# An attention block on one core: launches, a variance and the last image's end put elsewhere

### What does this kernel compute?

```python
x_tok = transpose(x)                                   # 16 x 1024 x 256
res = layernorm(x_tok, norm_w, norm_b)
q, k, v = (einsum('bsc,hcd->bshd', res, W) + b for each of Q, K, V)
attn = softmax(einsum('bshd,bthd->bhst', q, k) / sqrt(256), axis=-1)
o = einsum('bhst,bthd->bshd', attn, v)
o = einsum('bshd,hdc->bsc', o, O_W) + O_b + x_tok
m = layernorm(o, ln2_w, ln2_b)
out = gelu(m @ W1.T + b1) @ W2.T + b2 + o              # back to 16 x 256 x 32 x 32
```

### What was edited?

In the tables of the schedule the second launch of slot 15 goes to slot 8, the join and transposition for the first group of heads go from slot 29 to slot 30, slot 29's second launch goes behind the slot's last scores, VAR1_0 is read one exponential later, and the second half's square sum goes from slot 13 to slot 16. The 17th step becomes straight code of its own: the last residual is loaded into x1 two images ahead, means and variances come from two full matmuls each without GpSimd's pair sums, the Gelu table is loaded by a small activation ahead of its use, and Gelu runs in two halves.

```diff
-    29: ["NM0"], 30: ["W2_2"], 31: ["W2_3"],
+    30: ["W2_2", "NM0"], 31: ["W2_3"],
 }
-TWO_LAUNCHES = (0, 2, 5, 7, 13, 15, 18, 21, 24, 27, 29)
-FIRST_TWO_LAUNCHES = (0, 2, 4, 5, 6, 7, 8, 10, 13, 15, 18, 21, 24, 27, 29)
+TWO_LAUNCHES = (0, 2, 5, 7, 8, 13, 18, 21, 24, 27, 29)
+FIRST_TWO_LAUNCHES = (0, 2, 4, 5, 6, 7, 8, 10, 13, 18, 21, 24, 27, 29)
+SECOND_AT_END = {29}
...
-READ_AFTER = {"VAR1_0": 2, "QK5": 2, "QK6": 3}
+READ_AFTER = {"QK5": 2, "QK6": 3}
...
-             12: [("square", 2, 0)], 13: [("square", 2, 1)]}
+             12: [("square", 2, 0)], 16: [("square", 2, 1)]}
...
-JOINS = {13: 1, 29: 0}
+JOINS = {13: 1, 30: 0}
+
+TAIL = ["SUM3", "O0", "O1", "O2", "MEAN2_0", "O3", "MEAN2_1", "VAR2_0", "VAR2_1"] + [
+    f"{w}_{i}" for w in ("W1", "W2") for i in range(4)]
...
-    AHEAD = LAUNCHES_0 + 3 + len([t for t in TWO_LAUNCHES if t >= 29])
+    AHEAD = LAUNCHES_0 + 2 + len([t for t in TWO_LAUNCHES if t >= 30]) + 1
...
             def step(b, par):            # SyncE
-                if has(b, "mlp"):
+                if has(b, "mlp") and b < B:
                     at_least(sp, out_stored, 16 * HALVES * (b - 1))
                     sp.dma_start(y[:], img[b - 1]).then_inc(y_loaded, 16)
...
+                if b == B - 2:
+                    sp.wait_ge(z1_ready, z1_count(B - 3, HALVES - 1))
+                    sp.dma_start(x1[:], img[B - 1]).then_inc(last_loaded, 16)
...
+            read_aux("SUM3", B, B % 2)   # ScalarE, the last image's end
+            inverse_sum(B, UNITS - 1, B - 1)
+            for h in range(HALVES):
+                square_half(B, 2, h)
+            for h in range(HALVES):
+                inverse_deviation(B, 2, h)
+            nc.scalar.activation(nb[:, 0:1], eps[:, 0:1], ACT.Gelu)
+            for h in range(HALVES):
+                wait_used(act, *[aux(B, f"W1_{2 * h + k}") for k in range(KB)])
+                nc.scalar.activation(hidden[:, :, half[h]], hidden[:, :, half[h]], ACT.Gelu).then_inc(last_gelu, 1)
...
+            copy_pv(B - 1, UNITS - 1)    # VectorE; O, MEAN2 and W2 read and write x1 in place of y
+            divide(B, B - 1, UNITS - 1)
+            for task in ("O0", "O1", "O2", "MEAN2_0", "O3", "MEAN2_1"):
+                read_aux(task, B)
+            for h in range(HALVES):
+                normalise(B, 2, h)
+            for task in TAIL[TAIL.index("W1_0"):]:
+                read_aux(task, B)
...
                 elif task.startswith(("MEAN", "VAR")):     # TensorE
...
+                    if b == B:
+                        if kind == "mean":
+                            wait_used(pe, *[aux(b, f"O{2 * h + k}") for k in range(KB)])
+                        else:
+                            pe.wait_ge(squared, norms(b, which, h))
+                        src = x1 if kind == "mean" else hidden
+                        for k in range(KB):
+                            last = mm(dst, mean_ones[:], src[:, k, half[h]], k == 0, k == KB - 1)
+                        last.then_inc(aux_ready[bank], 1)
+                        return
...
-                    pe.wait_ge(gelu_ready, n + 1)
+                    if b == B:
+                        pe.wait_ge(last_gelu, i // 2 + 1)
+                    else:
+                        pe.wait_ge(gelu_ready, n + 1)
...
-                    for n, i in launches[1:]:
-                        scores_for_max(n, n % 2, i)
+                    if s not in SECOND_AT_END:
+                        for n, i in launches[1:]:
+                            scores_for_max(n, n % 2, i)
                     if has(b, "attend"):
                         scores_for_exp(b, s, 3)
+                    if s in SECOND_AT_END:
+                        for n, i in launches[1:]:
+                            scores_for_max(n, n % 2, i)
...
+            for s in (0, 1):             # TensorE
+                late_times_v(B, B % 2, s)
+            for task in TAIL:
+                aux_task(task, B, image_of(task, B))
```

More of the change, by code:

```diff
@@ L142, in tasks @@
     def tasks(b):
+        if b == B:
+            return TAIL
         return [t for s in range(SLOTS) for t in slot_tasks(b, s)]
@@ L153, in build @@
     assert SLOTS + len(TWO_LAUNCHES) == LAUNCHES
-    assert [slot_launches(b, s)[0] for b in (0, 1) for s in (13, 29)] == [(1, 0), (1, LAUNCHES_0), (2, 0), (2, LAUNCHES_0)]
+    assert slot_launches(0, 13)[0] == (1, 0) and slot_launches(1, 13)[0] == (2, 0)
+    assert slot_launches(0, 29)[-1] == (1, LAUNCHES_0) and slot_launches(1, 29)[-1] == (2, LAUNCHES_0)
     assert slot_launches(1, 0) == [(1, AHEAD), (1, AHEAD + 1)]
@@ L262, in build @@
         gelu_ready = sem("gelu_ready")
+        last_loaded = sem("last_loaded")
+        last_gelu = sem("last_gelu")
         img = x.rearrange("b (k p) h w -> b p k (h w)", p=P)
@@ L388, in store_half @@
                 wait_used(sp, aux(b, f"W2_{2 * h + KB - 1}"))
-                sp.dma_start(img_out[b - 1][:, :, half[h]], y[:, :, half[h]]).then_inc(out_stored, 16)
+                sp.dma_start(img_out[b - 1][:, :, half[h]], (x1 if b == B else y)[:, :, half[h]]).then_inc(out_stored, 16)
             load_image(0, None)
@@ L425, in _ @@
             step(0, 0)
-            for b in range(1, B + 1):
+            for b in range(1, B):
                 step(b, b % 2)
+            step(B, B % 2)
             sp.wait_ge(out_stored, 16 * HALVES * B)
@@ L605, in _ @@
             step(0, 0)
-            for b in range(1, B + 1):
+            for b in range(1, B):
                 step(b, b % 2)
+            read_aux("SUM3", B, B % 2)
[8 more added lines that the diff above has]
+                nc.scalar.activation(hidden[:, :, half[h]], hidden[:, :, half[h]], ACT.Gelu).then_inc(last_gelu, 1)
         @block.vector
@@ L666, in divide, with add_to_y @@
                 nc.vector.tensor_tensor(part, part, aux_ps[:, sums[0], :], ALU.mult).then_inc(aux_used[sums[0]], 1)
-            def add_to_y(i, bias, made):
+            def add_to_y(i, bias, made, to):
                 k, h = i % 2, i // 2
                 wait_product(dve, made)
-                nc.vector.scalar_tensor_tensor(y[:, k, half[h]], aux_ps[:, made[0], :], bias[:, k:k + 1], y[:, k, half[h]],
+                nc.vector.scalar_tensor_tensor(to[:, k, half[h]], aux_ps[:, made[0], :], bias[:, k:k + 1], to[:, k, half[h]],
                                                ALU.add, ALU.add).then_inc(aux_used[made[0]], 1)
@@ L685, in read_aux @@
                 elif task.startswith("O"):
-                    if task == "O0":
+                    if task == "O0" and b < B:
                         dve.wait_ge(y_loaded, 16 * b)
-                    add_to_y(int(task[1:]), bo, made)
+                    elif task == "O0":
+                        dve.wait_ge(last_loaded, 16)
+                    add_to_y(int(task[1:]), bo, made, x1 if b == B else y)
                 elif task.startswith("W2"):
-                    add_to_y(int(task[3:]), bb2, made)
+                    add_to_y(int(task[3:]), bb2, made, x1 if b == B else y)
                 elif task.startswith("W1"):
@@ L696, in read_aux @@
                 elif task.startswith("MEAN2"):
-                    centre(y, z2, int(task[-1]), made)
+                    centre(x1 if b == B else y, z2, int(task[-1]), made)
                 elif task.startswith("QK"):
@@ L779, in _ @@
             step(0, 0)
-            for b in range(1, B + 1):
+            for b in range(1, B):
                 step(b, b % 2)
+            copy_pv(B - 1, UNITS - 1)
[6 more added lines that the diff above has]
+                read_aux(task, B)
         @block.tensor
@@ L979, in _ @@
             step(0, 0)
-            for b in range(1, B + 1):
+            for b in range(1, B):
                 step(b, b % 2)
+            for s in (0, 1):
+                late_times_v(B, B % 2, s)
+            for task in TAIL:
+                aux_task(task, B, image_of(task, B))
 _PRE = "L0_conv_"
```

### Where does the old version spend its time?

How to read it: one execution, slowest core, us unless ns; L and a number is a source line. 1 busy time by engine, 2 the same in 40 slices (tenths; PEclk the granted TensorE clock), 3 DMA queues, 4 the chain that set the end, 5 groups by cost and what they waited for, 6 DMA issues and landing times. The chain is left out here.

```text
span 2326.4 us, 32504 instructions
## 1 busy us (share of the span) xinstructions
PE 2179.3 (94%) x12240; PEld 733.6 (32%) x12240; DVE 1733.4 (75%) x1520; ACT 1534.5 (66%) x2613; POOL 1844.1 (79%) x557
## 2 busy tenths in 40 slices
PE   6788999999999999999999999999999999998987
PEld 3322333333333333323333333333333333232222
DVE  7767777777778777777777777777777777776644
ACT  3356676767667676766767677676767767666662
POOL 2277988979798898979879897987989798787810
PEclk8779999999999999999999999999999999999999
DMA  4101112111121211112111111211111121101101
GB/s 104 32 6 41 46 46 64 31 52 46 28 64 46 61 29 41 50 41 64 46 54 30 42 49 46 64 46 49 34 37 55 46 64 27 47 19 37 55 1 54
DMA packets 65737, 104.64 MB, mean 45 GB/s; under 512 B 23856, under 2 KB 24624, under 8 KB 65584
## 3 DMA queue, kind: packets, MB, share of 16 engines
q1 hardware_dynamic: 65584, 102.57, 15.6%
HBM read 35.14 MB, written 16.78 MB: 22 GB/s over the span
## 5 line engine op out<-in xcount | busy, mean ns | idle before, releaser
L560 ACT ACTIVATE expo<-scores_t 128x512 f32<-128x512 f32 x2048 | 1152.6, 597 | 572.2 <-PE scores_t L787 561.0
L642 DVE TENSOR_REDUCE maxima<-scores_q 128x3 f32<-128x1536 f32 (+1 forms) x688 | 1200.1, 1744 | 370.9 <-PE scores_q L787 368.4
L361 POOL TENSOR_TENSOR exp_sum<-exp_sum,expo 128x2048 f32<-128x2048 f32 x294 | 1332.6, 4533 | 47.1 <-ACT expo L560 12.8
L787 PE MATMUL scores_t<-q_stack,k_stack 97*128 97x512 f16 x2048 | 715.3, 388 | 63.3 <-ACT expo L560 53.2
L787 PE MATMUL pv<-expo,v_tok 128*32 128x512 f32 x4096 | 550.5, 610 | 0.0
L361 POOL TENSOR_TENSOR exp_sum<-expo 128x2048 f32<-128x2048 f32 x62 | 281.4, 4539 | 282.6 <-PE aux_ps L787 247.8
L787 PEld LDWEIGHTS scores_t<-q_stack,k_stack 97*128 97x128 f16 x2048 | 185.1, 96 | 740.5 <-ACT expo L560 563.8
L787 PE MATMUL scores_q<-k_hi,q_hi 32*128 32x512 f16 x2048 | 272.9, 389 | 50.0 <-DVE maxima L642 42.0
L787 PEld LDWEIGHTS scores_q<-k_hi,q_hi 32*128 32x128 f16 x2048 | 71.5, 91 | 400.7 <-issue 342.4
L787 PE MATMUL aux_ps<-pair_sum,mean_ones 128*128 128x256 f32 x512 | 145.0, 390 | 17.3 <-POOL pair_sum L347 16.6
L787 PE MATMUL aux_ps<-hidden,w2t 128*128 128x512 f32 x256 | 132.7, 605 | 4.2 <-ACT hidden L565 4.2
(11 more groups left out here) (93 smaller groups left out, 1855.7 us busy)
## 6 DMA issues: line engine op xcount, KB each, us to landing
x<-in_x_dram SPq DMA_DIRECT2D x16, 1024.0 KB, 4.9
q_stack<-q_hi SPq DMA_DIRECT2D x256, 64.0 KB, 2.0
k_stack<-k_hi SPq DMA_DIRECT2D x256, 64.0 KB, 2.0
y<-in_x_dram SPq DMA_DIRECT2D x16, 1024.0 KB, 4.8
out_dram<-y SPq DMA_DIRECT2D x32, 512.0 KB, 2.8
k_stack<-k_lo SPq DMA_DIRECT2D x128, 64.0 KB, 2.0
q_stack<-q_lo SPq DMA_DIRECT2D x128, 64.0 KB, 2.0
expo<-in_L_conv_W_dram SPq DMA_DIRECT2D x2, 256.0 KB, 3.1
```

The source lines that it names most:

```text
L361: add(exp_sum[:], first, expo[:, t % RING], ALU.add).then_inc(tiles_added, 1)
L560: nc.scalar.activation(expo[:, s % RING, j, :], scores_t[:, (COL_TILES * s + j) % BANKS_T, :], ACT.Exp, scale=SCALE).then_inc(exp_ready, 1)
L642: nc.vector.tensor_reduce(maxima[:, of[0]:of[-1] + 1], scores_q[:, 0:len(of), :], AX.X, ALU.max).then_inc(max_ready, 1)
L787: return nc.tensor.matmul(dst, lhs, rhs, start=start, stop=stop, skip_group_check=True)
```

### How long did it take before?

| | |
|---|---|
| median of 3 runs | 2328.24 us |
| profiled execution: its own time | 2328.34 us |
| profiled execution: span | 2326.4 us |
| TensorE (PE) busy | 2179.3 us, 94% |
| VectorE (DVE) busy | 1733.4 us, 75% |
| ScalarE (ACT) busy | 1534.5 us, 66% |
| GpSimd (POOL) busy | 1844.1 us, 79% |
| GpSimd's sum of two halves, pair_sum | 1285 ns each on y |
| reduction of three score tiles, maxima | 1744 ns each |

### What did the forecast say?

TensorE was taken as the bound between opening and end, the end as a chain through all engines. From 2328.2 us, 9 us for the steady part and 7 us for the end came off: 2312 us, range 2299 to 2323.5 us.

### What happened to the run time?

About level: a run takes 0.39% less time than it did.

The changed kernel takes 2318.73 us (median of 6 runs, 2317.94 to 2321.68) against 2327.73 us before on the same chip: a ratio of 0.9961, 95% interval 0.9950 to 0.9971, 9 us less. The profiled execution took 2318.78 us, its span 2316.8 us against 2326.4 us.

The account below looks back on a forecast made before the run.

Parts of the forecast that it names:

- the steady part: Between opening and end: moving launches wins back only TensorE's waits, 0.6 us an image over 14 images, about 9 us.
- the end: Last chain through all engines: idle 4.21 us goes and W2 gets 3 us shorter, together about 7 us.
- No gain up to W1: In the end: W1 would begin and end where it does now, despite early residual and statistics by TensorE.
- The forecast of 1.7 us for such a product: In the end: each of four statistics products of two full matmuls takes 1.7 us, from three in 5.42 us.
- The pause of 4.21 us: Behind W1: with the Gelu table loaded ahead and halves overlapping W1's last products, TensorE's idle 4.21 us goes.
- W2 was forecast at 6.9 us: In the end: without the pause the four W2 products take 4 x 1.72 = 6.9 us, not 9.95, 3 us less.
- slot 29, on which I counted: One image's waits there, 0.60 us for maxima and 0.47 us for exponentials, where the second launch goes behind the last scores.
- What I named as a possibility and gave no price: Steady part: the launch moved from slot 15 to slot 8 may open a new wait; no size given.
- VAR1_0 read later: Steady part: reading the first variance one exponential later may shorten other waits; no size of its own.
- The way it could have ended slower: Next image's first-half shift lands late, holding TensorE 1.3 us in 15 images: 2341 us; slower by over 0.2% at 0.08.

### Why was the prediction right in direction and too large?

The forecast was 16 us less, 9 from the steady part and 7 from the end; measured were 9 us less, 3 and 6 to 7. The end came out as forecast, the steady part at a third. That the whole gain equals the 9 us forecast for the steady part alone is chance.

**The main cause.** The end gives most of it. With the new end alone the kernel took 0.9974 of the time before, 6 us less, and in its trace the stretch from the last attention division to the end shrank from 42.7 to 36.1 us. Inside that stretch it is Gelu alone: with Gelu back in one piece behind all W1 products and its table loaded there, everything else of the change kept, the stretch was 43.1 us against 36.0 us. How these 7.1 us divide between the table loaded ahead and the two halves is less sure. In one execution with the table ahead and Gelu still whole the stretch was 39.3 us, which would give the table 3.8 us and the halves 3.2 us. But 2.6 us of the table's share came from a granted clock that stayed up behind a pause of 2.96 us, and in that execution the clock also stayed up behind a wait of 3.42 us where it fell in the traces of the seven other kernels. Only the load itself, 1.28 us, is surely the table's.

**The end, step by step.** "No gain up to W1" was right: from the division to the last W1 result it took 24.6 us before and 25.2 us after, 0.6 us worse. The residual loaded early and GpSimd's sums taken away are real removals (the addition had waited 2.80 us for its DMA, each sum took 1.26 us), but the full matmuls took them back: the second half's mean began 10.6 us behind the division against 10.3 us, and its product took 1.96 us against 1.10 us. The forecast of 1.7 us for such a product came from three that ran in 5.42 us; that is 1.8 us each, and 1.72 us is the distance at which their results follow each other. The pause of 4.21 us was forecast to go and went; W2 was forecast at 6.9 us and took 7.03 us. The 3 us in W2 come from the granted clock. Before, behind the pause of 4.21 us, it was 0.50 up to 2318 us, the lower of its two levels (1.2 GHz of 2.4). The window shows it (us, busy time and count of each engine, granted clock of TensorE, DMA share, GB/s):

```profile
2312.00:2318.00 6.00, 5.55 (x7) 2.48 (x8) 0.75 (x1) 1.59 (x2) 0.00 (x0) 0.50 0.00 0
```

In the three traces with a pause of 4.21 to 4.24 us there, W2 took 9.73 to 9.95 us; in the four without a pause it took 7.03 us, at 1.00 in the changed kernel.

The table load is a case where a page can be set beside a row. The Trainium skill, page "ScalarE: Activation LUTs", section "What ACT_TABLE_LOAD costs", states about 1283 ns for the load and about 2.66 us with the drain for a switch of sets. The load took 1.28 us here, so the trace agrees on that; but Gelu began 0.01 to 0.02 us behind it, and taking it off the path shortened the pause from 4.24 to 2.96 us, by 1.28 us. With the engine idle before it, no more than the load was paid; for this load the measurement decides.

**The step that failed** is the term of the steady part, "I count 0.6 us an image over 14 images, about 9 us". (The product is 8.4 us, and the waits that it was to come from were 3.3 us of an image's 136.66 us, not 4 of 139.) An image got 0.17 us shorter (136.66 to 136.49 us), and the new slots alone took 0.9986 of the time before, 3 us less. In slot 29, on which I counted, the waits of 0.60 and 0.47 us became 0.42 and 0.42 us, and slots 29 and 30 together 0.34 us shorter. What I named as a possibility and gave no price was the larger item: the launch that left slot 15 came to stand in slot 8, behind the two launches of slot 7. Its leaving shortened slot 15 by 1.10 us, a wait of 0.60 us and its own work; its coming lengthened slot 8 by 1.26 us, of which 0.77 us is a wait in every image. Behind a two-launch slot, the products with V run ahead of the slot's first launch, so only one score product and half of an O product (1.3 us) are left between its two launches, and they share one buffer that VectorE must first reduce in 1.75 us. With the launch in slot 10 in its place the period fell to 135.65 us, 1.0 us below the kernel before: more than the 0.6 us forecast was there, and the slot chosen gave it back. With two-launch slots at 0, 2, 4, 6, 8 slot 8's wait went too, but slot 4 got one of 0.80 us, since VectorE was still centring (2.47 us), so a distance of two slots is not enough by itself.

**VAR1_0 read later** was counted among what may shorten waits. It swapped 0.53 us for the exponentials against 0.50 us for VectorE's normalisation: with the earlier reading put back, the first returned, the second went, and the period stayed the same. The square sum moved to slot 16 was not tried alone, but it won no time either: slots 10 to 14, 16 and 17 have the same length before and after within 0.01 us.

**The way it could have ended slower**, a shift that lands too late because its transposition moved a slot back, did not come about: from 200 us on TensorE has no wait for that DMA in the trace after. The 1.3 us an image put on it came from no row, and no run here shows a size for it.

### What carries over to other kernels?

A wait listed in the profile is not a saving: before counting it, follow the moved work to its new slot and compare, there, the work between the two uses of the buffer with the time that its reader takes, and the reader's queue ahead of it. In a tail where every engine waits for the next, look first at what stands alone on the path (a table load, a whole activation between two runs of matmuls), and at the granted clock of the matmuls behind the pause: here it cost 2.9 us behind a pause of 4.21 us. Where a loop repeats to 0.01 us, its period, and the length of each slot in it, tell differences of a tenth of a microsecond that the times of whole runs cannot.

### What did the runs show of the hardware?

The same instructions of TensorE run at either clock level from one execution to the next, which is one source of the scatter of the times. Behind a wait of 1.55 us in the last image the granted clock fell in the execution of the changed kernel but not in that of the kernel with Gelu in one piece and its table loaded late, which is the same there (wait 1.56 us). Their windows from that wait's end to the next, first the changed kernel:

```profile
2216.15:2226.16 10.01, 9.56 (x53) 2.57 (x53) 4.78 (x4) 6.45 (x13) 0.46 (x1) 0.83 0.00 0
```

then the kernel with Gelu in one piece:

```profile
2221.22:2229.73 8.51, 8.03 (x52) 2.36 (x53) 4.77 (x4) 6.33 (x13) 0.46 (x1) 1.00 0.00 0
```

0.83 against 1.00, and 10.0 against 8.5 us for the same work. The end has such a place too: behind the wait of 2.16 us for the last division, three O products took 5.39 us in the changed kernel (1.00) and 7.08 us in the kernel with two-launch slots at 0, 2, 4, 6, 8 (0.76), so one execution's stretch behind the division is not exact to better than about 2 us. In the opening the differences are larger: the transposition that stands at 300.3 us in the changed kernel's trace stands at 306.6 us in that of the kernel with Gelu in one piece, though nothing in the program differs up to there. The granted clock between 100 and 170 us is 0.78 against 0.71; but 2.1 us of the difference stand before 100 us, where it is 0.85 in both, so the clock is not all of it.
